# Row scatters on GpSimd: a wait after each issue, and one window of two in flight for all batches

### What is the reference?

```python
x = L0_attn_x
x = x + _layernorm(_L0_attn_ref(_layernorm(x)))
# _L0_ffn_ref(_layernorm(x)):
logits = xn @ gate_w.T
probs = jax.nn.softmax(logits, axis=-1)
tk_probs, tk_idx = jax.lax.top_k(probs, 2)
tk_probs = tk_probs / (jnp.sum(tk_probs, axis=-1, keepdims=True) + EPS)
w = jnp.sum(tk_probs[..., None] * onehot.astype(tk_probs.dtype), axis=1)
out = _swiglu(xf, sWg, sWu, sWd)
for e in range(NUM_EXPERTS):
    out = out + w[:, e:e + 1] * _swiglu(xf, Wg[e], Wu[e], Wd[e])
x = x + _layernorm(out)
```

### What was edited?

Each indirect transfer gets a second semaphore, `generated`, to which GpSimd adds 1 when it has finished the instruction, and GpSimd waits for it before it goes on. This holds for the scatters of both kinds. In `scatter`, the first five batches had a wait for all landings ahead of every fourth transfer; now they have one ahead of the first transfer of a batch and, from the third on, a wait for the landing of the transfer two in front, as batches 5 to 7 had before.

```diff
+        generated = sem("generated")
...
+            sent = [0]
+
+            def generated_by_now():
+
+                sent[0] += 1
+                pool.wait_ge(generated, sent[0])
+
             def scatter(k, par):
                 pool.wait_ge(slots_ready, k + 1)
                 for i in range(2 * NT):
                     t, c = divmod(i, 2)
                     at = k * 2 * NT + i
-                    if (i % LANES if k < FIRST else i) == 0 and at:
+                    if i == 0 and at:
                         for lane in lane_out:
                             pool.wait_ge(lane, 16 * (at // LANES))
-                    if k >= FIRST and i >= WINDOW:
+                    if i >= WINDOW:
                         pool.wait_ge(lane_out[(at - WINDOW) % LANES], 16 * ((at - WINDOW) // LANES + 1))
                     g.indirect_dma_start(slots_dram, bass.IndirectOffsetOnAxis(ap=slot_i[par][:, c * NT + t:c * NT + t + 1], axis=0),
-                                         u_row[par][:, t, :], None).then_inc(lane_out[i % LANES], 16)
+                                         u_row[par][:, t, :], None, engine_sem=generated).then_inc(lane_out[i % LANES], 16)
+                    generated_by_now()
...
-                    g.indirect_dma_start(routed_dram, bass.IndirectOffsetOnAxis(ap=yi[:, h % (2 * YB), at:at + 1], axis=0), yb[h % YB][:, at, :], None).then_inc(y_out[h % YB][t], 16)
+                    g.indirect_dma_start(routed_dram, bass.IndirectOffsetOnAxis(ap=yi[:, h % (2 * YB), at:at + 1], axis=0), yb[h % YB][:, at, :], None, engine_sem=generated).then_inc(y_out[h % YB][t], 16)
+                    generated_by_now()
```

### What did one profiled run look like?

How to read it: one execution, slowest core, us unless ns; L and a number is a source line. 1 busy time by engine, 2 the same in 40 slices (tenths; PEclk the granted TensorE clock), 3 DMA queues, 4 the chain that set the end, 5 groups by cost and what they waited for, 6 DMA issues and landing times.

```text
span 543.4 us, 9259 instructions
## 1 busy us (share of the span) xinstructions
PE 448.1 (82%) x2573; PEld 358.5 (66%) x2574; DVE 328.5 (60%) x1411; ACT 271.3 (50%) x629; POOL 272.1 (50%) x326
## 2 busy tenths in 40 slices
PE   5887999999999999699856979835799999798840
PEld 5665676857575757486645969724699888697520
DVE  7697989898988889156511246501123134994687
ACT  5554676666565665255323465202344454364863
POOL 4000055555555554645575545675456566666700
PEclk9997999999999999699986989965999999899995
DMA  7870011111111112663243445433565559974552
GB/s 233 286 300 11 1 46 43 45 45 44 45 45 38 45 43 75 176 188 131 74 142 104 153 127 154 154 110 106 175 189 164 167 184 286 340 259 153 194 209 116
DMA packets 41556, 73.37 MB, mean 135 GB/s; under 512 B 8771, under 2 KB 23622, under 8 KB 40486
## 3 DMA queue, kind: packets, MB, share of 16 engines
q1 hardware_dynamic: 32870, 54.07, 32.0%
q0 software_dynamic: 8640, 18.76, 9.6%
HBM read 45.41 MB, written 27.39 MB: 134 GB/s over the span
## 4 chain that ended last, share of the span: by engine, by line
PE 48%; DVE 15%; another core or an unknown queue 11%; ACT 7%; DMA 6%; SPq 6%; issue 6%; DVEq 1%; ACTq 0%
PE bank_g L888 9%; PE bank_h L898 8%; PE bank_p L888 8%; PE bank_h L742 3%; PE bank_g L742 3%; PE bank_t L877 3%; DMA keep<-in_L_attn_x 2%; PE bank_t L788 2%; DVE st_r L1200 2%; PE bank_p L674 2%; DMA slots_dram<-keep 1%; PE bank_h L769 1%; PE bank_t L730 1%; SPq L434 1%
## 5 line engine op out<-in xcount | busy, mean ns | idle before, releaser
L628 POOL DMA_INDIRECT slots_dram<-u_rows,slot_i x128 | 124.4, 972 | 144.6 <-DMA slots_dram<-u_rows,slot_i 58.7
L1280 DVE TENSOR_TENSOR hid_s<-act_s,bank_p 128x512 f32<-128x512 f32 x36 | 24.7, 687 | 102.9 <-remote 44.8
L898 PEld LDWEIGHTS bank_h<-wdn,hid_s 128*128 128x128 f32 x568 | 77.9, 201 | 13.5 <-issue 9.8
L888 PE MATMUL bank_p<-xbT,wgu_slots 128*128 128x256 f32 x284 | 79.1, 404 | 9.0 <-DVE hid_s L1280 8.4
L898 PE MATMUL bank_h<-wdn,hid_s 128*128 x568 | 78.9, 285 | 7.9 <-issue 5.7
L888 PE MATMUL bank_g<-xbT,wgu_slots 128*128 128x256 f32 x284 | 78.7, 400 | 8.1 <-issue 6.1
L888 PEld LDWEIGHTS bank_p<-xbT,wgu_slots 128*128 128x128 f32 x284 | 56.5, 202 | 21.4 <-DVE hid_s L1280 12.4
L888 PEld LDWEIGHTS bank_g<-xbT,wgu_slots 128*128 128x128 f32 x284 | 51.3, 201 | 13.6 <-issue 7.5
L638 POOL DMA_INDIRECT routed_dram<-pk,yi x40 | 40.3, 1008 | 35.3 <-ACT pk L1094 26.5
L1280 DVE TENSOR_TENSOR hid_s<-q_e,bank_p 128x512 f32<-128x512 f32 x35 | 23.9, 684 | 47.5 <-ACT q_e L987 16.4
L638 POOL DMA_INDIRECT routed_dram<-pqT,yi x38 | 38.5, 1013 | 16.1 <-issue 10.4
(11 more groups left out here) (313 smaller groups left out, 927.7 us busy)
## 6 DMA issues: line engine op xcount, KB each, us to landing
wgu_slots<-wgu_dram SPq DMA_DIRECT2D x71, 256.0 KB
xn<-slots_dram SPq DMA_DIRECT2D x36, 144.0 KB
v<-slots_dram SPq DMA_DIRECT2D x35, 144.0 KB
keep<-in_L_attn_x SPq DMA_DIRECT2D x8, 512.0 KB, 4.0
pair_rows<-routed_dram SPq DMA_DIRECT2D x4, 1024.0 KB
out_dram<-keep SPq DMA_DIRECT2D x7, 512.0 KB
wgu_dram<-keep SPq DMA_DIRECT2D x2, 1024.0 KB, 5.4
slots_dram<-u_rows,slot_i POOLq DMA_INDIRECT x128
```

Source lines behind the costliest of these rows:

```text
L628: g.indirect_dma_start(slots_dram, bass.IndirectOffsetOnAxis(ap=slot_i[par][:, c * NT + t:c * NT + t + 1], axis=0), u_row[par][:, t, :], N ...
L888: last = mm(bank[i % 2][:, c * W:(c + 1) * W], w_unit(i)[:, which * INTER + c * P:which * INTER + (c + 1) * P], xbT[:, i % XDEEP, :], star ...
L898: last = mm(bank[:, t * E:(t + 1) * E], hid[:, i % XDEEP, c * W + t * P:c * W + (t + 1) * P], wdn[:, ds(e, 1), c * E:(c + 1) * E].rearrang ...
L1280: v.tensor_tensor(hid[:, n % XDEEP, :], act_g[n % XDEEP], bank_p[n % 2][:, :], ALU.mult).then_inc(hid_sb, 1)
```

### How fast was the old version?

| | |
|---|---|
| time, median of 3 (lowest to highest) | 547.08 us (545.39 to 551.76) |
| profiled execution, its own time | 545.15 us |
| its span in the trace | 543.4 us |
| granted TensorE clock, mean | 0.929 |
| TensorE matmul busy | 448.1 us (82%) |
| VectorE busy | 328.5 us (60%) |
| GpSimd busy | 272.1 us (50%), 326 instructions |
| of it `scatter`, L628 | 124.4 us in 128, idle before them 144.6 us |
| chain that ended last, by engine | PE 48%, DVE 15%, another core or an unknown queue 11% |

### Did it help?

New time over old: 1.0147, so slower.

| | before | changed |
|---|---|---|
| time, median of 10 (lowest to highest) | 547.08 us (540.38 to 551.76) | 553.81 us (549.45 to 560.45) |
| profiled execution, its own time; span | 545.15 us; 543.4 us | 556.22 us; 554.5 us |
| granted TensorE clock, mean | 0.929 | 0.920 |
| first unit's rows copied by ScalarE at | 222.3 us | 216.6 us |
| from there to unit 38 | 170.8 us | 181.5 us |

The changed kernel is slower: the ratio is 1.0147, with a 95% interval of 1.0097 to 1.0198. The ratio leaves disturbed runs of either kernel out, so it is not the quotient of the two medians. The marks of the lower rows are ScalarE's copies of each unit's transposed rows (L1080 before, L1090 after), 71 of them. The kernel wins 5.7 us before the first unit and loses 10.7 and 6.1 us behind it; -5.7 + 10.7 + 6.1 = 11.1 us, the difference of the two spans.

A forecast was written before the change was run, and what follows sets the result against it. The prediction took VectorE's pace of about 28 us per batch to bound the attention stage, with GpSimd following. It summed -0.5 us of gain and +0.5 us of disturbance to about nothing: 547.0 us, range 543.5 to 552.0 us.

The forecast's parts named there:

- The new wait adds about 0.1 us to the gap of 0.30: All 270 scatters: added wait mostly hidden under landings or in spare room; +0.5 us of disturbance in the sum.
- The unit stage has room: Unit stage: two scatters of 1.26 us fall into a unit of some 4 us, leaving room for the added wait.
- With two in flight, a pair costs 3.06 us: Attention stage: a batch takes GpSimd 25.7 us instead of 27.4, so 1.7 us less.
- The gain lies off the path: Attention stage: only GpSimd waited for these scatters, VectorE paces batches at about 28 us; gain counted 0 to 1 us.
- The tail has 4 us of room: Kernel end: some 4 us spare before VectorE reads the last pair, more than 26 x 0.1 = 2.6 us of added wait.
- The strongest way to the other side: Completion semaphore 0.5 us late per scatter: batch 28.2 us or more, tail 13 us later, about 557 us; slower-by-over-1% chance 0.17.

### Why was the prediction wrong?

The main cause of the slowdown: the completion wait, where it also stands in the unit stage (the scatters of batches 6 and 7 and of the units). Taken out there and kept in the first six batches, the kernel took 541.8 us (537.8 to 546.5) instead of 553.8 (549.5 to 560.5). These 12 us outweigh what the rest of the change won, 5.7 us up to the first unit in the traces. Even that gain did not reach the end: with the completion wait everywhere, the kernel took 554.6 us with the old pause ahead of every fourth scatter in the first five batches, against 553.8 us with the window of two in flight.

- **The new wait adds about 0.1 us to the gap of 0.30 after each of 270 scatters, and +0.5 us to the time.** This step failed, and it decides the result: the term of 0.5 us measured 12. Back to back the wait adds nothing; the gap is still 0.30 us. It adds 0.47 to 0.50 us where the scatter must wait for something else, since that wait no longer rides on the scatter but comes ahead of it: from ScalarE's row to the scatter 0.75 us instead of 0.28, and a pair in a window of two 3.04 us instead of the 2.54 that it takes without the completion wait. The prediction looked for the price on the gap and found room for it everywhere; it never priced batches 6 and 7, which already had the window. They went from 24.9 and 22.4 us to 30.6 and 28.4. With the wait kept there but not after the units' own scatters the time was 545.1 us, with the reverse 545.3 us, so either half taken out gives back about 8.5 us. The two shares are not shown more finely than that.
- **The unit stage has room, as two scatters of 1.26 us fall into a unit of 4 us.** Wrong: this is an average over a stage with jams in it. Behind batch 7 the scatters of the waiting units come in one row: 16 and then 8 before, 24 after, until 384.6 us. In that row SyncE needed 17.37 us for four loads of rows, and TensorE waited from 379 to 392 us: the semaphore update behind products of it that ended at 373.9 us is recorded 13.0 us later, and ScalarE reads them 0.02 us after it. When every unit scatter waited for the landing two in front, the same four loads took 4.17 us and no update of TensorE between units 0 and 38 was over 1.44 us late. But the kernel before has such an update 13.2 us late as well, and the one with the completion wait in the first six batches alone has one 13.1 us late. So how much of the 12 us comes through this slowing, and how much through the later rows themselves, is open.
- **With two in flight, a pair costs 3.06 us.** The number is right, 3.04 us, by luck: it holds only because of the completion wait, which the sum had left out of it. Without that wait a pair takes 2.54 us.
- **The gain lies off the path, since nobody waits for these scatters; 0 to 1 us.** Wrong. VectorE's period from the third batch on fell from 28.1 to 26.4 us and the first unit came 5.7 us earlier, though no engine but GpSimd waited for a landing in either trace. It was not the speed of the scatters: with the window but no completion wait they took 20.5 to 22.0 us a batch instead of 25.5 to 26.0, and the period rose to 38 to 41 us. What changed was the pauses between them, and with them how late TensorE's semaphore updates came: between 60 and 200 us, 14 were over 0.3 us late before (12.8 us in sum), none in the changed kernel, and 20 with the window alone (95.6 us). Rows of four are not slow everywhere: the first two periods of the kernel before were 26.7 and 26.4 us.
- **The tail has 4 us of room.** Right: the last pair's load started 14.3 us ahead of its reader, and 9.8 us before. Still the stretch behind unit 38 grew by 6.1 us in the traces, and by 8.2 us against the kernel with the wait in the first six batches alone; why is open.
- **The strongest way to the other side, a completion semaphore that comes 0.5 us late on every scatter, for 557 us,** had the right direction and nearly the size of each step, in a wrong place: 0.47 to 0.50 us were found, but only where the scatter has another wait, and none back to back.

### What carries over to other kernels?

Price a new wait on an in-order engine at every place where that engine already waits, not only on the gap between instructions that run back to back: it can push the wait that used to ride on the instruction out ahead of it. An empty list of waiters does not put an engine off the path: if batches pace differently when only its rhythm changes, test the rhythm by itself. Apply such a change stage by stage; here the wait and the window together won 5.7 us up to the first unit in the traces, and the wait alone cost 12 us in the next stage.

### What did the runs show of the hardware?

- A long unbroken row of indirect scatters on GpSimd (1.26 us apart, DMA engines 17% busy at 59 GB/s) goes with late hand-overs from TensorE. In its run of some 15 us TensorE was busy 5.8 us and VectorE 5.4, against 14.6 and 14.3 in the 15 us before. Pauses of 0.8 us after each pair were enough to remove it in the attention stage. What path they share no run here shows.
- What is late is TensorE's semaphore update, by up to 13.2 us after the recorded end of the matmul in the kernel before; of VectorE's and ScalarE's matched updates none was over 0.03 us late in any of the eight traces. With every scatter of the unit stage paced by the landing two in front, the longest delay from unit 0 on was 1.44 us. Matmul ends are modelled, so the last product itself may be what was late.
- SyncE's register instructions, 0.03 to 0.06 us long by their medians, started 0.7 to 1.4 us apart during the row of 24 scatters in the changed kernel.
- A scatter that carries its data wait itself started 0.27 to 0.28 us after the data, one behind a separate wait 0.75 us after it (medians of 18 to 27 scatters in a trace).
